# Local-attention layers: probabilities divided before they are turned, values held stationary, normalising moved to GpSimd, inverse norms on ScalarE

**Profiler page.** The page is one execution under the profiler, slowest core; times in us unless marked ns, Lnnn a source line. Parts: engine busy times, 40 slices in busy tenths (PEclk is TensorE's granted clock), DMA queues, the critical chain, the costliest instruction groups (busy, mean ns, idle before and its releaser), DMA issues. The chain is left out here.

```text
span 4941.0 us, 167150 instructions
## 1 busy us (share of the span) xinstructions
PE 4252.7 (86%) x70698; PEld 3416.7 (69%) x70890; DVE 3619.7 (73%) x5894; ACT 2538.9 (51%) x3896; POOL 2847.1 (58%) x2141
## 2 busy tenths in 40 slices
PE   6996899999999999999999999999986668566766
PEld 6885777777777777777777777777763457456456
DVE  4445888888888888888888888888875553554453
ACT  2222455665556565655656655556553235434534
POOL 2223777777777777777777777777750065234034
PEclk9776999999999999999999999999998779768967
DMA  0001222222223222232222222222220201121022
GB/s 24 0 0 38 77 66 62 69 78 67 68 63 84 69 67 64 61 90 62 67 65 78 71 64 67 68 66 68 63 52 9 57 27 40 49 71 53 0 69 65
DMA packets 214198, 281.51 MB, mean 57 GB/s; under 512 B 58878, under 2 KB 103716, under 8 KB 212740
## 3 DMA queue, kind: packets, MB, share of 16 engines
q1 hardware_dynamic: 203972, 251.85, 19.7%
q0 software_dynamic: 9536, 19.55, 1.4%
HBM read 54.88 MB, written 18.28 MB: 15 GB/s over the span
## 5 line engine op out<-in xcount | busy, mean ns | idle before, releaser
L1526 POOL TENSOR_TENSOR local_rot<-local_rot,local_sines 128x512 f32<-128x512 f32 x768 | 954.9, 1278 | 826.8 <-DVE local_sines L1605 826.8
L1534 POOL TENSOR_TENSOR local_inv_norm<-local_norm2c,minus_half 128x16 f32<-128x16 f32 x384 | 1126.9, 2935 | 31.9
L1413 ACT COPY local_v_tile<-local_bank 128x1024 f32<-128x1024 f32 x192 | 195.1, 1016 | 712.0 <-PE local_bank L1186 701.9
L1184 PE MATMUL local_bank<-local_wqkv_hi,local_ys_hi 128*128 128x512 f32 x1152 | 491.8, 427 | 24.1 <-POOL local_ys_lo L1517 10.4
L1262 PE MATMUL local_bank<-ident,local_normed 128*128 128x128 f32 x3072 | 405.9, 276 | 89.3 <-DVE local_sines L1605 78.9
L1595 DVE TENSOR_TENSOR local_normed<-local_rot,local_inv_norm 128x1024 f32<-128x1024 f32 x384 | 455.1, 1218 | 31.8 <-issue 25.2
L1605 DVE TENSOR_TENSOR local_rot<-local_bank,local_table 128x1024 f32<-128x1024 f32 x384 | 467.2, 1217 | 8.8 <-issue 7.0
L1605 DVE TENSOR_TENSOR local_sines<-local_bank,local_table 128x1024 f32<-128x1024 f32 x384 | 466.6, 1215 | 0.0
L1610 DVE TENSOR_REDUCE local_norm<-local_squares 128x16 f32<-128x1024 f32 x384 | 464.0, 1209 | 0.0
L1185 PE MATMUL local_bank<-local_wqkv_lo,local_ys_hi 128*128 128x512 f32 x1152 | 454.8, 395 | 0.0
L1186 PE MATMUL local_bank<-local_wqkv_hi,local_ys_lo 128*128 128x512 f32 x1152 | 453.2, 393 | 0.0
(11 more groups left out here) (420 smaller groups left out, 9162.8 us busy)
## 6 DMA issues: line engine op xcount, KB each, us to landing
local_vals<-local_v_tile SPq DMA_DIRECT2D x1152, 130.0 KB
local_vals<-local_v_tile SPq DMA_DIRECT2D x672, 65.0 KB
local_stage<-in_L_ffn_Wqkv SPq DMA_DIRECT2D x6, 1536.0 KB
moe_w<-y_rows SPq DMA_DIRECT2D x32, 256.0 KB, 5.0
moe_w<-in_L_ffn_W SPq DMA_DIRECT2D x3, 2048.0 KB, 9.7
x_rows<-moe_rows SPq DMA_DIRECT2D x12, 512.0 KB, 3.9
local_wo<-in_L_ffn_Wo SPq DMA_DIRECT2D x6, 512.0 KB
moe_taken<-x_rows,moe_take POOLq DMA_INDIRECT x149
```

Source lines behind the costliest of these rows:

```text
L1184: nc.tensor.matmul(out, hi, wqkv_hi[:, d0:d1], start=True, stop=False)
L1526: last = nc.gpsimd.tensor_tensor(of_heads(rot, a)[:, :, to], of_heads(rot, a)[:, :, to], of_heads(sines, a)[:, :, of], ALU.add)
L1534: nc.gpsimd.tensor_tensor(inv_norm[:, cols], norm2c[:, cols], g.minus_half[:, cols], ALU.pow).then_inc(q["inv_norms_ready"], 1)
```

**Starting point.**

| | before |
|---|---|
| timed runs, median | 4944.17 us |
| profiled execution, its own time | 4942.88 us |
| span of the profile | 4941.0 us |
| busy over the whole span: PE, DVE, ACT, POOL | 86%, 73%, 51%, 58% |
| busy from 1000 to 2000 us (inside the phase): PE, DVE, ACT, POOL | 951, 879, 602, 730 us |
| granted TensorE clock, 1000 to 2000 us | 1.00 |
| first and last division (L1620), start | 509.1 and 3691.8 us |
| feed-forward matmuls in one step (L1338, three weights parts) | 2.84 us |

**Task.**

```python
def attn_layer(x, Wqkv, qs, ksc, Wo):
    q, k, v = jnp.split(x @ Wqkv, 3, -1)              # each to heads: 16 x 64
    q = l2norm(q) * qs                                # t / max(|t|, 1e-12)
    k = l2norm(k) * ksc
    q = q * cos * scale + rotate_half(q) * sin * scale
    k = k * cos * inv + rotate_half(k) * sin * inv
    out = local_attention(q, k, v)                    # blocks of 32 queries, window of 64 keys
    return out @ Wo
    ...
    # in local_attention
    sim = jnp.einsum('bhwie,bhwje->bhwij', bq, bk2) * QK_SCALE
    sim = jnp.where(mask, -jnp.finfo(sim.dtype).max, sim)
    attn = jax.nn.softmax(sim, -1)
    out = jnp.einsum('bhwij,bhwje->bhwie', attn, bv2)
    ...
for i in range(DEPTH):                                # DEPTH = 6
    x = attn_layer(shift_tokens(x), ...) + x
    x = ffn_layer(shift_tokens(x), ...) + x           # layer norm, 128 -> 2 x 341, gelu gate, 341 -> 128
```

**Modification.**

1. The column of ones goes; the values have 64 columns. VectorE sums the exponentials (`invert_sums`) and inverts the sums, and GpSimd multiplies the probabilities by them (`scale`) before TensorE turns them. `divide`, `turn_out` and the buffer `att` go.
2. In `weigh_values` the values are stationary (64 x 64) and the turned probabilities move (32 columns), so the result comes out turned. It is one call per step instead of two, at the end of TensorE's list. `copy_out` moves to the head of ScalarE's list. Wo's rows are loaded in another order to match.
3. The inverse norms come from ScalarE, Ln and then Exp with a factor of -0.5, once for queries and keys together; GpSimd keeps only the guard.
4. The multiplication by the inverse norms moves from VectorE to GpSimd; the rotation writes straight into `normed`.
5. TensorE's, ScalarE's, GpSimd's and VectorE's lists are reordered, and the bank waits with them.

```diff
-    SCORES, VALUES, PROBS, OUT_TURN = (0, 1), (2, 3), (0, 1), (2, 3)
+    SCORES, VALUES, PROBS = (0, 1), (2, 3), (0, 1)
-    WEIGHED, WO_BANK = ((0, 1), (4, 5)), 2
+    WEIGHED, WO_BANK = (4, 5), 0
...
# TensorE
                 def turn_probs(m):
-                    pe.wait_ge(q["exp_done"], tile("exp_done", m))
+                    pe.wait_ge(q["scaled"], tile("scaled", m))
+                    pe.wait_ge(q["y_added"], tile("y_added", m - 1))
...
+                def weigh_values(m):
+                    pe.wait_ge(vals_loaded[m % 2], vals_at(m, m - 1))
+                    pe.wait_ge(q["probs_t_ready"], tile("probs_t_ready", m))
+                    if is_tile(m + 1):
                         pe.wait_ge(q["qkt_copied"], tile("qkt_copied", m + 1))
...
                     for j in range(4):
                         for b in range(BLOCKS):
+                            for half in range(2):
+                                for odd in range(2):
+                                    rows, c = slice(HD * odd, HD * odd + HD), 2 * j + half
+                                    last = nc.tensor.matmul(bank[half * HD:(half + 1) * HD, WEIGHED[odd], j * P + b * BLOCK:j * P + (b + 1) * BLOCK],
+                                                            vals[rows, m % 2, b, c, :], probs_t[rows, c, b * BLOCK:(b + 1) * BLOCK], start=True, stop=True,
+                                                            tile_position=(HD * odd, HD * half))
                     last.then_inc(q["pv_done"], 1)
...
                         project_v(k + 1, k)
                     if is_tile(k + 2):
                         project_qk(k + 2, 0, k)
+                        project_qk(k + 2, 1, k)
+                    if is_tile(k + 1):
+                        turn_qk(k + 1, 0)
                     if is_tile(k - 1):
-                        turn_out(k - 1, k)
-                    if is_tile(k + 2):
-                        project_qk(k + 2, 1, k)
+                        project_out(k - 1)
+                    if is_tile(k + 1):
+                        turn_qk(k + 1, 1)
                     if is_tile(k):
                         turn_probs(k)
-                    if is_tile(k + 1):
-                        turn_qk(k + 1, 0)
-                        turn_qk(k + 1, 1)
-                    if is_tile(k):
-                        weigh_values(k, 0)
-                    if is_tile(k - 1):
-                        project_out(k - 1)
-                    if is_tile(k):
-                        weigh_values(k, 1)
                     if t == 0 and is_seq(n - 2):
                         ffn_a(n - 2, k)
...
                         ffn_gate(n - 1, k)
+                    if is_tile(k):
+                        weigh_values(k)
# ScalarE
+                def invert_norms(m):
+                    act.wait_ge(q["norms_guarded"], tile("norms_guarded", m))
+                    nc.scalar.activation(log_norm[:], norm2c[:], ACT.Ln).then_inc(q["logs_ready"], 1)
+                    act.wait_ge(q["logs_ready"], tile("logs_ready", m))
+                    act.wait_ge(q["qk_normed"], tile("qk_normed", m - 1))
+                    nc.scalar.activation(inv_norm[:], log_norm[:], ACT.Exp, scale=-0.5).then_inc(q["inv_norms_ready"], 1)
...
                 for k in range(-2, ALL + 8):
                     n, t = k // TILES, k % TILES
+                    if is_tile(k - 1):
+                        copy_out(k - 1)
                     if is_tile(k + 1):
+                        invert_norms(k + 1)
                         copy_v(k + 1)
                     if is_tile(k):
                         exponentials(k)
...
# GpSimd
-                    nc.gpsimd.tensor_tensor(inv_norm[:, cols], norm2c[:, cols], g.minus_half[:, cols], ALU.pow).then_inc(q["inv_norms_ready"], 1)
+                def scale(m):
+                    pool.wait_ge(q["sums_inverted"], tile("sums_inverted", m))
+                    rows = scores[:].rearrange("p c a k -> p (c a) k")
+                    nc.gpsimd.tensor_tensor(rows, rows, inv_sum[:].rearrange("p c a -> p (c a)").unsqueeze(2).to_broadcast([P, HEADS, WIN]),
+                                            ALU.mult).then_inc(q["scaled"], 1)
...
+                def normalise(m, a):
+                    pool.wait_ge(q["rotated"], tile("rotated", m, a + 1))
+                    pool.wait_ge(q["inv_norms_ready"], tile("inv_norms_ready", m))
+                    nc.gpsimd.tensor_tensor(of_heads(normed, a), of_heads(normed, a), inv_norm[:, a * HEADS:(a + 1) * HEADS].unsqueeze(2).to_broadcast([P, HEADS, HD]),
+                                            ALU.mult).then_inc(q["qk_normed"], 1)
...
+                    if is_tile(k + 1):
+                        normalise(k + 1, 0)
+                        normalise(k + 1, 1)
+                    if is_tile(k):
+                        scale(k)
                     if is_tile(k + 2):
                         rotate(k + 2, 0)
                         rotate(k + 2, 1)
...
                     if is_tile(k + 2):
-                        invert_norms(k + 2, 0)
-                        invert_norms(k + 2, 1)
+                        guard_norms(k + 2)
# VectorE
+                def invert_sums(m):
+                    dve.wait_ge(q["exp_done"], tile("exp_done", m))
+                    nc.vector.tensor_reduce(sums[:], scores[:], AX, ALU.add).then_inc(q["summed"], 1)
+                    dve.wait_ge(q["summed"], tile("summed", m))
+                    nc.vector.reciprocal(inv_sum[:], sums[:]).then_inc(q["sums_inverted"], 1)
...
                     if is_tile(k):
                         centre(k)
-                    if is_tile(k + 1):
-                        normalise(k + 1, 0)
-                        normalise(k + 1, 1)
+                        invert_sums(k)
                     if is_tile(k + 2):
                         products(k + 2, 0)
+                    if is_tile(k - 1):
+                        add_output(k - 1)
+                    if is_tile(k + 2):
                         products(k + 2, 1)
                         sum_squares(k + 2, 0)
+                        sum_squares(k + 2, 1)
```

More of the change, by code:

```diff
@@ L1032, in body @@
         norm2c = sb("norm2c", [P, 2 * HEADS])
+        log_norm = sb("log_norm", [P, 2 * HEADS])
         inv_norm = sb("inv_norm", [P, 2 * HEADS])
@@ L1038, in body @@
         probs_t = sb("probs_t", [P, CH, P])
[L1039 to L1042, removed]
+        v_tile = sb("v_tile", [P, 2, CH, HD])
+        vals = sb("vals", [P, 2, BLOCKS, CH, HD])
+        sums = sb("sums", [P, CH, 2])
+        inv_sum = sb("inv_sum", [P, CH, 2])
         att_t = sb("att_t", [P, CH, P])
@@ L1070, in body @@
         CONST_LOADS, FFN_LOADS = 16 * 4, 16 * 11
-        PE_MADE = ("scores_done", "v_projected", "qk_projected", "probs_turned", "qk_turned", "out_turned", "pv_done", "wo_done",
+        PE_MADE = ("scores_done", "v_projected", "qk_projected", "probs_turned", "qk_turned", "pv_done", "wo_done",
                    "ffn_turned", "ffn_back", "gate_done", "a_done", "w2_done")
-        ACT_MADE = ("exp_done", "v_copied", "squared", "probs_t_ready", "qkt_copied", "out_copied", "ys_hi_ready", "y_tok_ready", "y_hat_ready", "xn_ready", "gelu_done")
-        DVE_MADE = ("max_ready", "centred", "qk_normed", "products_ready", "norms_ready", "sums_inverted", "att_ready", "y_added",
+        ACT_MADE = ("exp_done", "v_copied", "squared", "probs_t_ready", "qkt_copied", "out_copied", "ys_hi_ready", "y_tok_ready", "y_hat_ready", "xn_ready", "gelu_done",
+                    "logs_ready", "inv_norms_ready")
+        DVE_MADE = ("max_ready", "centred", "products_ready", "norms_ready", "summed", "sums_inverted", "y_added",
                     "stats_ready", "aggregated", "var_ready", "shift_ready", "prod_ready", "seq_done")
-        POOL_MADE = ("rotated", "norms_guarded", "inv_norms_ready", "ys_ready", "rstd_ready")
+        POOL_MADE = ("rotated", "scaled", "norms_guarded", "qk_normed", "ys_ready", "rstd_ready")
         def credit(eng, made):
@@ L1128, in load_wo @@
                     sp.wait_ge(q["wo_done"], tile("wo_done", layer * PER_LAYER - 1))
-                    sp.dma_start(wo[:], w["Wo"][layer].rearrange("(c p) d -> p c d", p=P)).then_inc(wo_loaded, 16)
+                    rows = w["Wo"][layer].rearrange("(j half odd p) d -> half odd p j d", half=2, odd=2, p=HD)
+                    for half in range(2):
+                        for odd in range(2):
+                            sp.dma_start(wo[half * HD:(half + 1) * HD, 4 * odd:4 * odd + 4], rows[half, odd]).then_inc(wo_loaded, 16)
                 def load_ffn(layer):
@@ L1201, in make_scores @@
                     pe.wait_ge(q["qkt_copied"], tile("qkt_copied", m))
-                    pe.wait_ge(q["att_ready"], tile("att_ready", m - 1, 1))
+                    pe.wait_ge(q["probs_t_ready"], tile("probs_t_ready", m - 1))
                     t = m % TILES
@@ L1221, in project_v @@
                         pe.wait_ge(split_lo, 3 * (m // PER_LAYER) + 3)
```

(73 more changed lines are left out.)

21 lines of the change are left out of this document (3 added, 18 removed).

**Effect.** The edit cost 8.8% of the run time.

The kernel took 5381.46 us (median of 8 runs, 5367.81 to 5384.13) against 4943.81 us before: a ratio of 1.0881, 95% interval 1.0869 to 1.0893, or 438 us more. The profiled execution took 5372.75 us, its span is 5371.0 us.

A forecast was written before the change was run, and what follows sets the result against it. A closed loop from one tile's weighing to the next was to bound the kernel: 14.3 us, plus 1.3 for feed-forward and 2.4 for weighing, an 18.0 us step, 1.5 longer over 192 tiles; 5220 us forecast, range 5060 to 5400.

The forecast's parts named there:

- the sum that gave 276: Step time in the phase: loop, feed-forward and weighing make 18.0 us, 1.5 longer, over 192 tiles 290 us.
- the two tables in every tile: ScalarE's Ln after Exp, and the Exp behind it, each load a table in every tile: 1.283 us each, 2.57 together.
- The closed loop: copy_out waits for the previous tile's weighing, then inverse norms, normalising, scaling, turning and copying precede the next weighing: 14.3 us.
- its list, put at 16 to 17 us a step: GpSimd's normalise, scale, rotate, guard and the norms' return trip through ScalarE: 16 to 17 us, no relief for the step.
- The feed-forward parts: TensorE matmuls of up to 2.84 us between turning and weighing, outlasting the copy by about 1.3 us on average.
- The wider weighing: TensorE's weighing with 64 stationary columns instead of 32: 1.7 to 3.4 us, likeliest 2.4, against 2 x 0.86 before.
- The relief of VectorE: About 2.4 us per tile net comes off VectorE, which was not the limit.
- the removed turning: turn_out, 8 turnings, leaves TensorE's list: about 1.0 us per step.

**Why the prediction had the direction right and the cause wrong.**

The forecast was 5220 us in a range of 5060 to 5400, with 0.85 on slower; measured were 5381.46 us. The time is slower and in the range, but the size is 438 us where 276 us were forecast, and the sum that gave 276 does not describe this kernel. That the time fell inside the range was luck: the loop that was to set the step does not set it, and the wait that brings half of the loss stood in the sum at nothing.

**The main cause.** In one of four steps the change puts the matmuls `ffn_back` (four turnings of y_hat, the normalised tokens that ScalarE makes from VectorE's last work of the step) ahead of the weighing. They wait 4.7 us for y_hat, the ready weighing stands behind them, and after the empty time TensorE runs for some 7 us at a mean clock of 0.56, so that the weighing takes 3.6 us instead of 2.0. With `ffn_back` put behind the weighing, and the rest of the change kept, the kernel took 5167.25 us, 214 us less. With `ffn_back` put ahead of the weighing in the kernel before, and nothing else changed, it took 5194.8 us, 248 us more. With VectorE's part of y_hat moved early and all else as changed, the wait fell to 2.8 us and the kernel took 5262.17 us, 119 us less. So about half of the 438 us is the place of four turnings in a list.

**The step that failed: the two tables in every tile.** The prediction read from the program's first layer that an Ln behind an Exp loads a table, and the Exp behind it again, 1.283 us each, and put 2.57 us into every tile. The rows were read rightly and did not carry over: here Ln and Exp, between the exponentials of one tile and the next, loaded none. The reason stands in the diff, in two lines that the prediction did not use and the excerpt ahead of it leaves out: `preload_act_table_set("natural_log_exp_and_others")` is called once ahead of the phase and again behind every gelu. The trace has these calls as 1 and 48 loads and no other load between gelus, while the first layer, which has no such call, still shows its 16. No run leaves the calls out, so what the tables would cost without them stays open. The Trainium skill, "ScalarE: Activation LUTs", section "Table sets: the hidden batching unit", says that one set holds both exp and ln and that ln and then exp cost one load. By that rule no load per tile was due, and the trace of the change agrees (none for 53 of each in 1000 us). The 16 loads of the first layer show that this rule does not hold by itself wherever Ln and Exp meet.

**The closed loop did not set the step.** The prediction added copy_out, tables, inverse norms, two normalisings, scaling, turning and copying to 14.3 us, with 1.3 us for the feed-forward part and 2.4 us for the weighing to 18.0 us, and let the weighing of one tile wait for that of the last. Without the tables, and with GpSimd's products at 1.9 us where 2.5 were put in, the normalising ends early: in the step that begins at 2001.8 us it ended at 2006.9, and TensorE came to turn its result at 2008.2, after its own projections. Over all tiles the scaling ended 1.2 us (median) before TensorE came to turn its result. The copied probabilities lay ready for 2.1 to 2.5 us before they were weighed, and 4.7 us in the step with `ffn_back`. GpSimd even waits 207 us in 1000 for the inverse norms; its list, put at 16 to 17 us a step, was busy 615 us of 1000, about 11.7 us a step of 19. The loop has slack, and the forecast's terms for it were not on the path.

**The feed-forward parts were sized by their matmuls alone.** The prediction let them outlast the copy of the probabilities by 1.3 us on average, from durations of up to 2.84 us. The shortest of the four parts, four turnings of 1.1 us, is the one that cost most, by what it waits for: its wait for y_hat is the term that the sum put at nothing, and it measured 4.7 us. It was harmless behind the weighing (0.9 us of waiting before), and was counted by its duration alone although the diff moved the weighing behind it.

**The wider weighing was sized well.** The estimate was 1.7 to 3.4 us, likeliest 2.4; it takes 2.0 us at the full clock, from its first weight load to that of the next block, 0.4 more than the 1.6 of before. `turn_out` gave back 0.83 us per tile, about the 1.0 forecast.

**The other half of the loss** is a sum of smaller things, read from the traces and only partly tried, so their shares are argued and not shown. With `ffn_back` back behind the weighing, 223 us remain. Per tile the wider weighing adds 0.4 us (75 us over 192 tiles) and `turn_out` saves 0.83 us (159 us). Holes in TensorE's instruction stream inside the scores add 122 us (145 against 23). In three of four steps TensorE waits 0.78 us more for VectorE's products, 112 us over 144 steps, and in the fourth some 1.6 us more in all, 77 us. At four borders between layers TensorE waits for the weights Wo, which the change loads in four parts and needs earlier in the step: 18.8 us in all, where the kernel before did not wait for them. These come to 246 us, so some of them overlap or are a little too large. With the sums of the probabilities left out of VectorE's list the time fell by 40 us only (5127.47 us): TensorE's idle time ahead of the second turning of queries and keys fell by 82 us, but 50 us came back ahead of the feed-forward parts and the scores. With the feed-forward parts between weighing and scores the holes inside the scores fell from 124 to 19, but the kernel took 5236.32 us, since TensorE then waited 1.2 us per step for the copied probabilities. How much of the 122 us can be had back stays open.

**The relief of VectorE and the removed turning** were right, but the relief came to nothing, and the 159 us of the turning were outweighed: VectorE's busy time fell from 879 to 636 us in 1000, but TensorE, the bound, was 95% busy before and 84% after.

**What to carry to other kernels.**

When a diff reorders an in-order engine's list, write beside each block what it waits for and when that is ready, and not only how long it lasts: here the shortest of four feed-forward parts cost half of the loss. A wait that is hidden in the old order shows in the profile as a short idle time in front of a block; check what stood ahead of it to fill the time, and whether the new order still puts ready work there. Whether a table load is due is read from all of the lines that a change brings, here two calls that name the table, and not from another phase of the same program.

**What the runs showed of the hardware that was not expected.**

TensorE can stand for want of instructions. The 512 short instructions of weighing and scores back to back stop 124 times in 192 tiles for 1.04 us on average, half of the times 1.25 to 1.57 us after a 16 KB instruction packet has started (such a packet takes 1.03 us, and one came for every 255.6 instructions), and all 124 at the same place of a block of 256 instructions. With a feed-forward part in between only 19 such stops are left in the scores, and 30 stand in the weighing. The Trainium skill, "Runtime: NRT & Kernel Launch", section "Instruction fetch mechanics", says that instructions come in blocks of 16 KiB and that crossing a block is mostly hidden. The packets of 16 KB agree; that it is hidden does not hold for these bursts.

An empty stretch of 4.5 us on TensorE, with the clock at 1.00 ahead of it, was followed by 7.4 us at a mean granted clock of 0.56, most of it at the lower of the two levels of 1.2 and 2.4 GHz. A hole of 4.8 us thus cost more than 4.8 us: the weighing behind it took 1.6 us longer.

A product of 1024 elements with a broadcast operand takes 1.92 us on GpSimd, less than twice the 1.27 us of one with 512 elements in halves of 32.
